# Four batches instead of two by hat products in units 0, 4, 8 and 12, with the pieces of a step in another order

### What is the reference?

```python
off = jnp.einsum('bwkc,ock->bow', xr, w_off) + b_off[None, :, None]
dy, dx = off[:, 0::2], off[:, 1::2]
px = base[None] + dx
x0 = jnp.floor(px)
frac = px - x0
v0 = _gather_cols(xt, x0i, l)        # 0 where the position lies outside
v1 = _gather_cols(xt, x0i + 1, l)
wy = jnp.maximum(0.0, 1.0 - jnp.abs(dy))
val = wy[:, None] * ((1.0 - frac)[:, None] * v0 + frac[:, None] * v1)
out = jnp.einsum('bckw,dck->bwd', val, w_def) + b_def
# tokens, then h = h + attention(layernorm(h)); h = h + experts(layernorm(h)),
# the experts being 8 (the two best of each token) and a shared one, 128 wide
```

### Which lines change?

In units 0, 4, 8 and 12 (`FULLER`) the fifth and sixth batch too go by hats: these units issue 24 gathers and make hats for four batches. The positions of the two more batches have a DRAM buffer (`pwx`) and tiles (`PXE`, `WYE`, `XNE`) of their own, and their results go to the places in `VT` that `combine` would have filled. For unit 0, the offsets and positions of the first two batches are computed alone, from the first piece of x, and its first 12 gathers wait for these alone. The four lists of `ORDER` are new, and `SHIFTED` lets an engine run some pieces a step earlier or later than `AHEAD` has them. Three products of the set-up use other PSUM banks, and some waits on constants move. The core of the diff:

```diff
+FULLER = (0, 4, 8, 12)
...
-         "y": 3, "t": 4, "x": 4}
+AHEAD = {"m": 0, "e": 0, "r": -1, "f": -2, "g": -2, "d": -2, "c": 1, "b": 1, "n": 1, "h": 2, "k": 1, "a": 3, "p": 3,
+         "q": 3, "y": 3, "t": 4, "x": 4}
+SHIFTED = {
+    "tensor": {"n0": 2, "fs": -1, "gc": -1, "f0": -1, "m0": 1, "m1": 1},
+    "vector": {"n0": 2, "g0": -1, "n1": 2, "m1": 1, "r7": 0, "g1": -1, "r8": 0, "m2": 1, "g2": -1, "m3": 1, "g3": -1, "m4": 1, "r10": 0, "g4": -1, "r11": 0, "g5": -1, "n2": 2, "r12": 0, "g6": -1, "n3": 2, "r6": 1, "c0": 2, "c1": 2, "c2": 2, "r13": 0, "r14": 0},
+    "scalar": {"fs": -1, "m0": 1, "r6": 0},
+    "sync": {},
+}
 ORDER = {
-    "tensor": ("n0 fs gc g0 n1 f0 ds m0 f1 m1 r7 d0 g1 f2 r8 m2 g2 f3 m3 r9 g3 m4 d1 r10 m5 f4 m51 d2 g4 f5 m52 r11 g5 n2 "
-               "f6 r12 g6 d3 f7 g7 d4 d5 n3 d6 b3 d7 d8 a3 a4").split(),
-    "scalar": ("gc fs r6 f0 m0 k0 f1 r7 f2 k1 f3 m3 r9 m41 m4 m5 f4 m51 f5 m52 k2 f6 r12 k3 h0 h1 f7 h2 h3 a3 a4").split(),
-    "vector": ("r6 c0 r7 g0 m1 g1 r8 m2 n0 g2 m3 g3 m4 r10 g4 c1 r11 g5 r12 g6 c2 n1 r13 g7 r14 b3 d8 d9 a4 t0 t1 t2 t3").split(),
-    "sync": ("x0 y0 e0 e1 e2 p0 d9 q0").split(),
+    "tensor": ("r7 ds f1 r8 n1 g0 f2 g1 m2 r9 f3 m3 g2 n2 d0 f4 g3 r10 d1 f5 m4 m5 d2 n3 m51 g4 f6 m52 n4 r11 n5 "
+               "d3 g5 f7 r12 d4 g6 n6 n7 d5 b3 g7 d6 d7 d8 a3 fs a4 m0 gc n0 f0 m1").split(),
+    "scalar": ("f0 r7 k0 gc f1 k1 f2 k2 f3 r9 k3 m3 f4 k4 f5 m41 m4 k5 m5 m51 f6 k6 k7 k8 k9 k10 k11 m52 h0 f7 "
+               "h1 r12 h2 r6 a3 h3 fs m0 a4").split(),
+    "vector": ("g7 b3 d8 d9 r7 t0 a4 c0 m1 r8 g0 n0 g1 m2 c1 g2 m3 g3 m4 r10 c2 g4 n1 r11 g5 t1 r12 t2 n2 r13 t3 "
+               "n3 r14 g6 r6").split(),
+    "sync": ("e0 e1 e2 x0 d9 y0 p0 q0").split(),
 }
 
...
+        def fuller_before(u):
+
+            return sum(f < u for f in FULLER)
+
+        def dense_before(u):
+
+            return 2 * u + 2 * fuller_before(u)
+
+        def later(u):
+
+            return WG if u == 0 else 0
+
...
-                    u = s + AHEAD[name[0]]
+                    u = s + SHIFTED[engine].get(name, AHEAD[name[0]])
...
+                if u in FULLER:
+                    v = fuller_before(u)
+                    sp.wait_ge(pwx_out, 6 * 16 * (v + 1))
+                    if v:
+                        sp.wait_ge(dense_read, dense_before(FULLER[v - 1] + 1))
+                    sp.dma_start(PXE[:, :], pwx[v:v + 1, 1].broadcast_to([128, NG * WP * 8])).then_inc(pxx_in, 16)
+                    wy = pwx[v:v + 1, 0].rearrange("a (g n) -> g a n", g=NG)
+                    for g in range(NG):
+                        sp.dma_start(WYE[32 * g:32 * g + 32, :], wy[g].broadcast_to([32, WP * 8])).then_inc(wyx_in, 16)
...
+                if u in FULLER:
+                    v = fuller_before(u)
+                    if v:
+                        sp.wait_ge(dense_read, dense_before(FULLER[v - 1] + 1))
+                    sp.dma_start(XNE[:, :, :], x[NB * u + GB - 2:NB * u + GB, :].rearrange(
+                        "b (p n) -> p b n", p=128)).then_inc(xnx_in, 16)
...
-            load_first(sp, (0, 1))
+            load_first(sp, (0, 2))
...
-                pool.wait_ge(idx_ready, u + 1)
-                for bp in range(GP):
-
+                for bp in range(GP - 1 if u in FULLER else GP):
+                    if u == 0 and bp == 0:
+                        pool.wait_ge(idx_first, 1)
+                    else:
+                        pool.wait_ge(idx_ready, u + 1)
...
-            load_first(act, (2, 3))
+            load_first(act, (1, 3))
...
+            def first_offsets_out():
+                act.wait_ge(off_first, 1)
+                act.activation(off4[:, 0:32 * WG], bank[5][:, 0:32 * WG], ACT.Identity,
+                               bias=cs["boff"][:, 0:1]).then_inc(off_first_ready, 1)
...
+                    if b >= 2 and u not in FULLER:
+                        return
+                    n = 2 * (dense_before(u) + b) + half
+                    src, bb = (PXB[h][:, :], b) if b < 2 else (PXE[:, :], b - 2)
                     if b == 0 and half == 0:
                         act.wait_ge(px_in[h], 16 * (m + 1))
-                    wait(act, dense_full, 4 * u + 2 * b + half - 1)
+                    if b == 2 and half == 0:
+                        act.wait_ge(pxx_in, 16 * (fuller_before(u) + 1))
+                    wait(act, dense_full, n - 1)
...
-            pieces.update({f"{'hk'[b]}{2 * half + i}": hats(b, half)[i] for b in range(2) for half in range(2) for i in range(2)})
+            pieces.update({f"{'hkkk'[b]}{4 * max(b - 1, 0) + 2 * half + i}": hats(b, half)[i]
+                           for b in range(4) for half in range(2) for i in range(2)})
...
+                wait(dve, pwx_out, 6 * 16 * fuller_before(u))
+                places(u, a, NBLK, idx_ready, rest_ready)
...
+            def places(u, a, z, placed, rested):
+
+                h = u % 2
+                chain(dve.tensor_tensor(px[:, a:z, :], offT[:, a:z, 4:8], base[:, a:z, :], ALU.add))
+                z = min(z, GBLK)
+                pxg, rrg = px[:, a:z, :], rr[:, a:z, :]
+                chain(dve.tensor_scalar(rrg, pxg, -0.5, 0.0, ALU.add, ALU.max))
+                chain(dve.tensor_scalar(rrg, rrg, float(L - 2), ROUND, ALU.min, ALU.add))
+                dve.tensor_tensor(idx[h][:, 4 * a:4 * z].rearrange("p (t n) -> p t n", n=4), rrg,
+                                  rowb[:, a:z].unsqueeze(2).broadcast_to([128, z - a, 4]), ALU.add).then_inc(placed, 1)
+                wait(dve, e_abs, 2 * u)
+                ins = dve.scalar_tensor_tensor(rest[:, a:z, :], rrg, ROUND, pxg, ALU.subtract, ALU.subtract)
+                if rested:
+                    ins.then_inc(rested, 1)
+                else:
+                    chain(ins)
+
+            def first_places():
+
+                dve.wait_ge(ot_first, 1)
+                dve.transpose(offT[:, 0:WG, :].rearrange("p t r -> p (t r)"), bank[5][:, 0:32 * WG]).then_inc(ot_first_read, 1)
+                dve.wait_ge(ot_first_read, 1)
+                places(0, 0, WG, idx_first, None)
...
+                    if bp == GP - 1 and u in FULLER:
+                        return
...
-                    dve.wait_ge(dense_full, 4 * u + 2 * b + 2)
-                    dve.wait_ge(wy_in[h], 16 * NG * (m + 1))
+                    if b >= 2 and u not in FULLER:
+                        return
+                    dve.wait_ge(dense_full, 2 * (dense_before(u) + b + 1))
+                    got = bank[0][:, 0:2 * HW].rearrange("p (c w n) -> p c n w", c=2, n=4)
+                    if b < 2:
+                        dve.wait_ge(wy_in[h], 16 * NG * (m + 1))
+                        dst = VT[:, :, GCOLS + W * b:GCOLS + W * b + W].rearrange("p (n c) w -> p c n w", c=2)
+                        src = WYB[h][:, :]
+                    else:
+                        dve.wait_ge(wyx_in, 16 * NG * (fuller_before(u) + 1))
+                        dst = VT[:, :, GCOLS - 96:GCOLS].rearrange("p (n c) (w i) -> p c n i w", c=2, i=2)[:, :, :, b - 2, 0:W]
+                        src = WYE[:, :]
                     wait(dve, tok_full, u)
-                    dst = VT[:, :, GCOLS + W * b:GCOLS + W * b + W].rearrange("p (n c) w -> p c n w", c=2)
-                    got = bank[0][:, 0:2 * HW].rearrange("p (c w n) -> p c n w", c=2, n=4)
-                    wy = WYB[h][:, :].rearrange("p (w i n) -> p i n w", i=2, n=4)[:, b, :, 0:W]
+                    wy = src.rearrange("p (w i n) -> p i n w", i=2, n=4)[:, b % 2, :, 0:W]
                     for c in range(2):
                         ins = dve.tensor_tensor(dst[:, c], got[:, c], wy, ALU.mult)
                     ins.then_inc(dense_read, 1)
+                    if b == 3:
+                        dve.wait_ge(dense_read, dense_before(u + 1))
+                        dve.sem_inc(g_free, 1)
+                        dve.sem_inc(vt_ready, 1)
...
+            turn_x(0)(0, 0)
+            turn_x(1)(0, 0)
+            first_places()
+            turn_x(2)(0, 0)
+            turn_x(3)(0, 0)
+            steps("vector", pieces, -3, -1)
...
+            def offsets(psum, c, z):
+
                 for r in range(2):
                     for g in range(4):
                         q = 4 * r + g
-                        mm = pe.matmul(bank[0][32 * g:32 * g + 32, 0:XCOLS], wof[:, q, :], XT[:, q, :],
+                        mm = pe.matmul(psum[32 * g:32 * g + 32, c:z], wof[:, q, :], XT[:, q, c:z],
                                        start=(r == 0), stop=(r == 1), skip_group_check=True)
-                mm.then_inc(off_full, 1)
+                return mm
...
+            def first_places():
+
+                pe.wait_ge(x_turned, 1)
+                offsets(bank[5], 0, 32 * WG).then_inc(off_first, 1)
+                pe.wait_ge(off_first_ready, 1)
+                pe.matmul(bank[5][:, 0:32 * WG], cs["selm"][:, :], off4[:, 0:32 * WG], start=True, stop=True).then_inc(ot_first, 1)
...
+                    if b >= 2 and u not in FULLER:
```

(95 more changed lines are left out.)

24 lines of the change are left out of this document (13 added, 11 removed).

### What did one profiled run look like?

One profiled execution on the slowest core, in us unless ns is written; L12 is line 12 of the kernel. 1 busy time (PEld: TensorE's weight loads), 2 busy tenths in 40 slices (PEclk: granted clock), 3 DMA queues, 4 the chain that ended last, 5 costly groups with the idle time before them and its releaser, 6 DMA issues.

```text
span 852.1 us, 17031 instructions
## 1 busy us (share of the span) xinstructions
PE 698.3 (82%) x6294; PEld 409.0 (48%) x6294; DVE 605.7 (71%) x1399; ACT 535.5 (63%) x983; POOL 564.6 (66%) x594
## 2 busy tenths in 40 slices
PE   1135676789898899989898989899898989998796
PEld 0023344445465555555454645555554545555453
DVE  4127746768787878788787877787888868686552
ACT  1057374747676777768676766677686868754422
POOL 2777777777777777777777777777777777730000
PEclk9558888799999999999999998999999999999989
DMA  6978766566694848564767767494856274220101
GB/s 151 225 154 193 119 138 108 127 89 170 87 186 85 184 85 155 113 149 117 102 144 99 171 85 182 89 184 87 146 121 114 71 106 91 63 47 11 27 0 19
DMA packets 130016, 97.81 MB, mean 115 GB/s; under 512 B 86828, under 2 KB 118148, under 8 KB 129932
## 3 DMA queue, kind: packets, MB, share of 16 engines
q1 hardware_dynamic: 107296, 55.46, 28.7%
q0 software_dynamic: 18640, 38.08, 28.0%
q10 hardware_dynamic: 3996, 3.17, 1.5%
HBM read 88.74 MB, written 7.90 MB: 113 GB/s over the span
## 4 chain that ended last, share of the span: by engine, by line
PE 54%; DVE 14%; DMA 13%; ACT 13%; issue 3%; SPq 2%; ACTq 0%; DVEq 0%
PE bank L897 10%; PE bank L775 8%; PE bank L920 7%; PE bank L736 7%; DMA est<-SQHC 5%; DMA SC<-est 5%; ACT SC L434 4%; ACT HT L384 4%; DVE XT L511 4%; PE bank L811 3%; PE bank L869 2%; PE bank L852 2%; PE bank L908 2%; DVE VT L594 2%; PE bank L750 2%
## 5 line engine op out<-in xcount | busy, mean ns | idle before, releaser
L343 POOL DMA_INDIRECT G<-in_x,idx x576 | 558.9, 970 | 190.3 <-issue 174.3
L384 ACT ACTIVATE HT<-PXB,c_lneg 128x736 f32<-128x736 f32 x192 | 159.8, 898 | 30.5 <-DMA PXB<-pw 24.3
L775 PE MATMUL bank<-HT,XN 128*32 128x184 f32 x3072 | 140.2, 334 | 24.8 <-DVE offT L520 9.4
L897 PE MATMUL bank<-Z,c_w1e 128*128 128x376 f32 x288 | 131.7, 540 | 27.4 <-ACT HE L465 25.9
L775 PEld LDWEIGHTS bank<-HT,XN 128*32 128x32 f32 x3072 | 97.5, 114 | 71.9 <-DVE offT L520 18.6
L391 ACT ACTIVATE HT<-HT 128x2208 f32<-128x2208 f32 x64 | 130.4, 2038 | 1.2
L465 ACT ACTIVATE HE<-bank,c_fb 128x376 f32<-128x376 f32 x128 | 72.8, 569 | 76.3 <-PE bank L897 58.9
L920 PE MATMUL bank<-GE,c_w2e 128*128 128x376 f32 x256 | 106.3, 512 | 0.0
L686 DVE TENSOR_TENSOR GE<-HE,bank 128x376 f32<-128x376 f32 x128 | 69.0, 539 | 34.2 <-PE bank L908 15.1
L736 PE MATMUL bank<-VT,c_wdef 128*128 128x380 f32 x256 | 87.1, 494 | 7.4 <-DVE VT L594 7.4
L575 DVE TENSOR_TENSOR G<-G,bank 128x1536 f32<-128x1536 f32 x48 | 83.9, 1748 | 5.7 <-DMA G<-in_x,idx 5.2
(11 more groups left out here) (141 smaller groups left out, 908.3 us busy)
## 6 DMA issues: line engine op xcount, KB each, us to landing
xt<-in_x SPq DMA_DIRECT2D x248, 96.0 KB
PXB<-pw SPq DMA_DIRECT2D x16, 768.0 KB
G<-in_x,idx POOLq DMA_INDIRECT x576
XN<-in_x SPq DMA_DIRECT2D x16, 384.0 KB, 3.6
est<-SQHC SPq DMA_DIRECT2D x32, 141.0 KB
WYB<-pw SPq DMA_DIRECT2D x64, 48.0 KB
out<-OUTS SPq DMA_DIRECT2D x64, 44.0 KB
SC<-est SPq DMA_DIRECT2D x16, 69.0 KB
```

The source lines that it names most:

```text
L343: pool.indirect_dma_start(out=G[h][:, col, :], out_offset=None, in_=x.rearrange("b (l c) -> (b l) c", c=C), in_offset=bass.IndirectOffsetO ...
L384: act.activation(HT[half][:, c, :, :].rearrange("p g (w n) -> p g w n", n=4), PXB[h][:, :].rearrange("p (g w i n) -> p i g w n", g=NG, i=2 ...
L775: mm = pe.matmul(bank[0][32 * g:32 * g + 32, HW * c:HW * c + HW], XN[h][:, b, C * ch + 32 * c:C * ch + 32 * c + 32], HT[half][:, k, g, :], ...
L897: pe.matmul(cols(2), w1e[:, e, :], Z2[h][:, :], start=True, stop=True).then_inc(up_full, 1)
```

### What were the times without the change?

| what | value |
|---|---|
| median of 3 runs | 856.43 us (855.55 to 862.14) |
| profiled execution: its own time | 853.89 us |
| profiled execution: span of the trace | 852.1 us |
| TensorE busy, matmuls | 698.3 us (82%) |
| VectorE busy | 605.7 us (71%) |
| ScalarE busy | 535.5 us (63%) |
| GpSimd busy | 564.6 us (66%) |

### Faster or slower?

Run time went up by 5.0%.

The changed kernel takes 899.99 us (median of 10 runs, 894.68 to 904.99) against 856.29 us before (10 runs): 1.050 times as long, with a 95% interval of 1.0465 to 1.0534. The profiled execution took 900.35 us with a span of 898.6 us.

The account below looks back on a forecast made before the run. No engine alone was taken to bound the steady part, with GpSimd full and TensorE busy 42 of 46 us; early, gathers set the pace. The sum was 856 - 16 + 25 - 29 - 5 = 831 us, range 808 to 857.

Parts of the forecast that it names:

- the start: Early part, where TensorE idles 28 us from 90 to 188 us: 16 us of the early idle time come back.
- the three fuller units: Units with four hat batches after unit 0: extra hat batches add 8.2 us each to TensorE's path, 25 us in all.
- the plain steps: Twelve steps with two hat batches, new order: TensorE at 96%, about 43.8 us each, 2.4 us less, 29 us in all.
- the drain: End of the kernel: somewhat better packed, may give 5 us, called a guess.
- The gathers as a limit: GpSimd, full with 36 gathers per 46 us step, sets the early pace; about 61 us fewer gathers end its limit.
- The other side: Near 875 us if ScalarE holds fuller steps and plain steps stay at 46 us, waits not at gathers; slower: 0.12.

### Why was the prediction wrong?

The forecast was 831 us and faster; the measured time is 900 us, 1.050 times that of before. A step here is the time from one unit's token product (`b3`) to the next; a fuller step is that of a unit with four hat batches, a plain one that of a unit with two. The main cause is that the steps of units 4, 8 and 12, which now carry four hat batches, became 60 us long, and nothing was won in the others. With the four hat batches kept in unit 0 alone, the kernel took 870.9 us, so these three units cost 29 us of the 44; in the profiled runs each such step, with the one behind it, is 11.1 us longer. By the terms of the forecast's sum, in the profiled executions against the one before: the start -16 us, measured +2.4; the three fuller units +25, measured +37; the plain steps -29, measured +1.2 from the fourth product to the last; the drain -5, measured +5.5.

**The gathers as a limit.** The forecast read a GpSimd that is full for 46 us of a 46 us step, and took from it that fewer gathers would give time back: 16 us early, and room for shorter plain steps. This is the step that failed. With 24 gathers in every unit and the old order, the kernel before took 851.0 us, 0.990 times its time (interval 0.980 to 0.999): GpSimd then waited 171 us for positions between 188 and 748 us, a step from the fourth token product on still took 45.9 us on average, and the fourth token product started at 215.1 us against 215.3, so the gathers did not set the early pace either. GpSimd was full because 36 gathers happen to last as long as the step (45.8 us by busy time and issue gaps, 558.9 + 174.3 us over 576; the forecast's 190.3 us also hold waits at the start and would give 46.8), and no engine waited for it for long. The waits of the kernel before could have told this; this is the only one on gathers among those of VectorE, which uses what they fetch (us in total, times, longest):

```profile
DVE G L575 <- DMA G<-in_x,idx: 5.2, 1, 5.2
```

It lies between 90 and 188 us. The Trainium skill's page "Perfetto Trace Analysis" says, under "Identifying the Most-Contended Engine", to find the most-contended engine by its occupancy and to optimize that one first. By the busy time alone that was not GpSimd here (426.5 us from 188 to 748 us, VectorE 447.1); it is full only with the 133.2 us of its issue gaps counted, as the forecast counted them, and relieving it was worth at most 2%.

**The plain steps.** The forecast let TensorE reach 96% and the plain steps fall from 46.2 to 43.8 us, 29 us in all. They stayed at 46.3 us (46.5 before, over the same six units). TensorE is busy some 42.5 us of them, and the rest are waits in lists that every engine takes in order. Taking away the largest one (VectorE waiting for the attention estimates, and TensorE behind it, 3.6 us in a plain step) by moving the scores behind other pieces left the kernel at 901.2 us: the wait moved to the PSUM bank that the offsets, hat products and token products share (3.4 us a step). What would shorten the plain steps was not found.

**The fuller steps.** The forecast charged them TensorE's 8.2 us each, 25 us for three. They cost 11.1 us each, 33 us, against the same order without them. In the step of unit 4 TensorE is busy 51.5 us and idle 8.5; in the plain step of unit 6 it is busy 42.5 us and idle 3.7. With ScalarE's extra hats shrunk to almost nothing and TensorE's products kept, 5.2 us of the 11.1 were left (one run); 5.9 us are thus ScalarE's. The extra 18 us of ScalarE work are not hidden, because the last products and the token product behind them wait for the last hats. That three half batches of hats also stand ahead of the copy of the estimates costs about 2.6 us: with the copy put first the kernel took 892.9 us (1.039, interval 1.031 to 1.047, which touches that of the changed kernel, so this share rests on the steps of one profiled execution each). The 5.2 us that are not ScalarE's, with TensorE's products, VectorE's reads of them and the loads in it, were not taken apart.

**The start.** The forecast gave back 16 us; the fourth token product starts at 217.6 us against 215.3. Unit 0's gathers do start earlier, at 15.3 us and not at 21.9, and the last of its 24 is issued at 44.1 us. But GpSimd then waits 15.6 us: the positions of unit 1 are computed at 59.7 us, against 58.9 before, so its gathers begin at 60.7 us and not at 67.1. Unit 0's token product moved from 79.5 to 94.4 us: its hats begin at 49.2 us (46.3 before), when the positions have come back from DRAM, there are now eight half batches of them, and the last is done at 90.0 us. With the extra hats made cheap the product started at 87.6 us. The next step is 9 us shorter, so most of the loss is made up, and no more.

**The drain.** The forecast guessed 5 us less behind the last token product; it takes 91.7 us and not 86.2. With four hat batches in unit 0 alone it was 93.0 us, so this comes with the new order, in whose drain ScalarE waits 17.3 us for VectorE's maxima in two waits. No run took it apart.

**The other side.** The case that the forecast gave for slower, ScalarE holding the fuller steps and plain steps that stay at 46 us because their waits are not at the gathers, is what happened, except that ScalarE's part is 5.9 of 11.1 us. Its 875 us fell 25 us short. It had no term for the new order itself: with the fuller steps gone from units 4, 8 and 12 the kernel still took about 13 us more than before, part of it in the drain.

### What carries over to other kernels?

An engine that is full is a limit only if something waits for it: look up its waiters before counting on its relief, and test it by leaving work out, which here cost one small edit. Where engines work through fixed lists in order, work moved to an idle engine is free only if its last result is not what the next link needs; here 18 us on an engine busy 63% of the time cost 5.9 us a unit. And a stall that a table of waits names is not worth its length: taken away, it may come back at the next shared buffer.

### What did the runs show that was not expected?

GpSimd's saved time could not be banked. Each unit's positions are computed once a step, so in the changed kernel GpSimd, done with 24 gathers, waited for the next unit's positions and then had to issue 36 gathers in a plain step like before. From 188 to 748 us these waits are 85 us, 10 to 18 us at a time around each fuller unit and 1 to 2 us in the other steps.

TensorE's granted clock was 0.94 in the step of unit 4 and 0.93 from 323 to 370 us of the changed kernel, and 1.00 in the step between them; before it was 0.99 from 284 to 330 us and 0.96 in the step from 307.5 to 353.7 us. The levels are 1.2 and 2.4 GHz, so a part of the windows below 1.00 passed at the lower one. The length of TensorE's waits does not tell them apart: the longest was 4.7 us in the step of unit 4, 3.3 us in the step at 1.00, 3.6 us in the plain step at 0.93, and 1.0 us in the step of before at 0.96. What set the clock in them stays open. It cost little: in the step of unit 6, at 0.93, TensorE is busy 42.5 of 46.2 us, in the steady stretch before, at 0.99, 42.0 of 46.
